# GpSimd's last expert splits in one go behind the attention units, and the last norm's roots behind them

## What was changed

The order of GpSimd's instructions behind the last attention unit: the wait for the first gates is dropped, all 13 remaining operations of `rest` come at once, and the roots of pair 1's last norm come last. `go_on(rest, 4 * E)` runs `rest` to its end. No other engine's program changes.

```diff
                 if 5 <= u < 2 * UNITS - 4:
                     go_on(rest, 1)
-            go_on(rest, 7)
-            pool.wait_ge(d_gate, 1)
-            go_on(rest, 3)
+            go_on(rest, 4 * E)
             invert(NORM_D, 1)
-            go_on(rest, 4 * E)
```

## The computation

```python
x = x + L1_xattn(layernorm(x), ctx)          # 16 heads of 64
# L1_ffn on xn = layernorm(x):
gates = softmax(xn @ Wg + bg)                # 8 experts
g = gates * (one-hot of the two best);  g = g / sum(g)
h = gelu(einsum('btd,edh->bteh', xn, W1) + b1)      # 128 -> 512, every expert
eo = einsum('bteh,ehd->bted', h, W2) + b2           # 512 -> 128
x = x + einsum('bte,bted->btd', g, eo)
```

## Baseline

| what | before |
|---|---|
| measured time, median of 3 (lowest to highest) | 130.89 us (130.41 to 130.91) |
| the profiled execution: its own time / span of the slowest core | 130.66 us / 128.8 us |
| busy: PE, ACT, DVE, POOL | 119.6 (93%), 105.4 (82%), 95.9 (74%), 69.3 us (54%) |
| granted TensorE clock | 1.0 on all cores |
| GpSimd scaling of one expert's matrix (L313, L316), one | 0.62 us |
| end of GpSimd's 7 operations behind the last unit | 81.55 us |
| 78 to 98 us: PE waits for DVE L1280 | 1.3 us in two waits, the longest 1.1 us |
| 96 to 127 us: PE busy | 30.36 of 31.00 us |

### Profiler output for the unedited kernel

One profiled execution on the slowest core, in us unless ns is written; L12 is line 12 of the kernel. 1 busy time (PEld: TensorE's weight loads), 2 busy tenths in 40 slices (PEclk: granted clock), 3 DMA queues, 4 the chain that ended last, 5 costly groups with the idle time before them and its releaser, 6 DMA issues.

```text
span 128.8 us, 3294 instructions; the slowest of 8 cores (128.2 to 128.8 us)
## 1 busy us (share of the span) xinstructions
PE 119.6 (93%) x1162; PEld 93.5 (73%) x1162; DVE 95.9 (74%) x290; ACT 105.4 (82%) x299; POOL 69.3 (54%) x91
## 2 busy tenths in 40 slices
PE   6997999799999999999999989999969999999992
PEld 2375544365356676888888778999869999999992
DVE  0667998495762898678767975879897896857783
ACT  4168967798789983999999985999959999999940
POOL 2008898799569973797979689393940000000000
PEclk9999999999999999999999999999999999999999
DMA  3993079989600000000000000000000000100001
GB/s 108 176 298 148 17 172 275 307 258 369 252 1 3 5 0 0 0 0 8 0 3 5 0 0 0 5 0 0 5 0 0 5 3 0 48 0 0 5 0 41
DMA packets 4420, 8.10 MB, mean 63 GB/s; under 512 B 620, under 2 KB 1460, under 8 KB 4404
## 3 DMA queue, kind: packets, MB, share of 16 engines
q1 hardware_dynamic: 4404, 7.89, 21.0%
HBM read 7.63 MB, written 0.26 MB: 61 GB/s over the span
## 4 chain that ended last, share of the span: by engine, by line
PE 73%; DVE 13%; POOL 5%; issue 5%; ACT 3%; DVEq 0%; POOLq 0%
PE ps L629 6%; PE ps L587 6%; PE ps L679 5%; PE ps L681 5%; PE ps L680 5%; PE ps L598 5%; PE ps L635 5%; PE ps L612 5%; PE ps L637 5%; PE ps L636 5%; PE ps L451 5%; PE ps L530 4%; DVE work L1066 3%; PE ps L556 3%; DVE top L1056 2%
## 5 line engine op out<-in xcount | busy, mean ns | idle before, releaser
L904 ACT ACTIVATE pr<-ps,nmax 128x128 f32<-128x128 f32 x64 | 22.8, 388 | 3.7 <-DVE nmax L1150 3.6
L403 POOL TENSOR_TENSOR pr<-pr,prec 128x512 f32<-128x512 f32 x16 | 16.6, 1040 | 7.0 <-DVE prec L1158 7.0
L962 ACT ACTIVATE kT<-ps,cols_sb 128x256 f32<-128x256 f32 x44 | 17.2, 474 | 2.8 <-PE ps L637 2.5
L635 PE MATMUL ps<-xhi,w1hi 128*128 128x256 f16 x64 | 17.4, 273 | 0.0
L636 PE MATMUL ps<-xlo,w1hi 128*128 128x256 f16 x64 | 17.4, 273 | 0.0
L637 PE MATMUL ps<-xhi,w1lo 128*128 128x256 f16 x64 | 17.4, 273 | 0.0
L1264 DVE TENSOR_TENSOR kT<-kT 128x1024 f16<-128x1024 f32 x10 | 13.0, 1301 | 4.7 <-ACT kT L976 4.7
L679 PE MATMUL ps<-w2hi,kT 128*128 128x128 f16 x88 | 15.3, 219 | 1.2 <-DVE vA L1280 1.1
L681 PE MATMUL ps<-w2hi,kT 128*128 128x128 f16 x88 | 15.3, 219 | 0.0
L680 PE MATMUL ps<-w2lo,kT 128*128 128x128 f16 x88 | 15.3, 219 | 0.0
L904 ACT ACTIVATION_READ_ACCUMULATOR pr<-ps,nmax 128x1 f32 x64 | 14.6, 228 | 0.0
(11 more groups left out here) (165 smaller groups left out, 338.0 us busy)
## 6 DMA issues: line engine op xcount, KB each, us to landing
w1raw<-w SPq DMA_DIRECT2D x8, 256.0 KB, 8.4
w2raw<-w SPq DMA_DIRECT2D x8, 256.0 KB, 9.4
wk_sb<-wk SPq DMA_DIRECT2D x1, 512.0 KB, 6.8
wv_sb<-wv SPq DMA_DIRECT2D x1, 512.0 KB, 8.8
wq_sb<-wq SPq DMA_DIRECT2D x1, 512.0 KB, 8.7
wo_sb<-wo SPq DMA_DIRECT2D x1, 512.0 KB, 10.2
wa_sb<-wa SPq DMA_DIRECT2D x2, 192.0 KB, 5.5
rows_sb<-rows SPq DMA_DIRECT2D x1, 320.0 KB, 8.0
```

Of the source, the lines that this page charges most:

```text
L403: pool.tensor_tensor(pv, pv, prec[:, u % 4, :].unsqueeze(2).to_broadcast([P, 4, P]), ALU.mult).then_inc(c_norm, 1)
L635: pe.matmul(dst, wh, ah, start=True, stop=False)
L904: ins = act.activation(blk(pr[:, u % 4, :], a), blk(bank(u % 4), a), ACT.Exp, scale=-1.0, bias=nmax[:, u % 4, a:a + 1], accum_out=psums[:, ...
L962: act.activation(hid[s % 3][:, c, :], bank(L1[c])[:, 0:HALF], ACT.Gelu, scale=1.0 / W1SCALE, bias=cols[:, C_MB1 + k:C_MB1 + k + 1]).then_i ...
```

## Forecast, written ahead of the run

TensorE was taken to bound the expert stage's first steps. A new stop of about 2.3 us, less the 1.08 us stop that goes, made the kernel 1.2 us longer: 131.9 us, range 130.1 to 133.0.

## Measured

Run time stayed within half a per cent, up by 0.31%.

The changed kernel takes 131.17 us against 130.76 us for the kernel before in the same runs (medians): ratio 1.0031, 95% interval 1.0017 to 1.0045. It is slower by about 0.4 us, clear of the noise and a third of what was forecast. Three of the nine runs of the changed kernel, in which some cores had a lower TensorE clock (about 0.83), took 145 us; they are left out of the ratio, and the median of the other six is 131.12 us.

A forecast was written before the change was run, and what follows sets the result against it.

The forecast's parts named there:

- The stop that would go: TensorE's 1.08 us idle before layer 2 of step 3 goes, because the normalisation runs alone and the combination comes earlier.
- That the two engines exclude each other: In the first expert steps GpSimd and VectorE hold each other up: a 1.15 us subtraction takes 2.14 beside a residual split.
- how much one engine's queue costs the other: From 81.55 us, GpSimd's 5.8 us and one 1.23 us split follow one another; the second split ends near 89.6 us.
- The cost term: TensorE, ready for the second split at 87.27 us, stops for about 2.3 us.
- this reading: Small operations slip in between two GpSimd operations, cutting the 1.2 us loss to about half a microsecond.
- the gap before the gates stood in for the collision: GpSimd's idle 2.39 us before 83.94 us, removed by the change, stood in for its collision with VectorE's splits and gates.

## Afterwards

### Why the prediction was right in direction and wrong in size

The forecast was slower, 131.9 us in a range of 130.1 to 133.0, with a chance of 0.62 on slower. Measured were 131.17 us against 130.76: a loss, and within the wide range, but of 0.4 us where about 1.2 was worked out. The mechanism, two engines that hold each other up, was right; the price put on it was not.

**The main cause of the outcome.** The expert stage, from TensorE's first expert matmul to its last, runs in 16 steps; in each, layer 2 waits for VectorE's residual split of the hidden layer (the lower fp16 half) and for the combination, which adds the gated result of the step two before. With all of GpSimd's remaining operations back to back, the last expert's three, now ahead of the roots of the last norm's variances, hold up VectorE's gate operations, and TensorE is late by 1.68 us at layer 2 of step 2. The same three no longer hold up the last norm's normalisation, and this gives back 1.16 us at step 3. The difference is the measured loss: the stage is 0.5 us longer on every core (49.34 us and not 48.83 on the slowest). Both halves stood alone. With the last expert's three operations nearly left out of the kernel before, the kernel took 129.53 us and the stage 47.71 us, 1.12 us less than before: that is the gain. With the wait for the gates dropped and only these three left behind the roots, layer 2 of step 2 started as early as before, 1.68 us earlier than after the change, with the same late first split: so the price is that of the three operations in their new place, and not of the first split. With GpSimd's last six operations nearly left out the kernel took 129.16 us, with no stop of TensorE in the stretch.

**The stop that would go.** The forecast took the whole idle time before layer 2 of step 3, 1.08 us, as the gain, from a normalisation that took 1.76 us beside a subtraction. That was right: it took 0.60 us after the change, and nearly leaving out the last expert's three operations gave 1.12 us.

**That the two engines exclude each other.** Right for all the meetings that made the result: a sum on 16 columns took 1.02 us after the change and 0.17 us with GpSimd's six operations nearly left out. One pair that did not exclude each other is told at the end. By the Trainium skill, page "SBUF — State Buffer", section "Who interferes with whom", a VectorE instruction with two SBUF inputs contends with a GpSimd instruction that reads SBUF, and so does one in a 2-port performance mode; one with at most one SBUF input outside those modes does not. The trace agrees: the combinations, which have one input in PSUM, took 0.60 us for two beside the subtractions and without them.

**The step that failed: how much one engine's queue costs the other.** The forecast let every gate operation wait for one GpSimd operation, so that GpSimd's whole 5.8 us and one split of 1.23 us would follow one another and the second split would end near 89.6 us, 2.3 us too late for TensorE. It ended at 88.03 us, and layer 2 of step 1 was late by 1.11 us, half of that. Two things were overestimated. The small operations come in independent pairs, and after one hold-up both of a pair slip in: the two scalings of the gates took 0.64 us together, the two products 0.57. And the second split reached the gap between two subtractions first, at 86.82 us, so that GpSimd's last one waited (2.23 us and not 1.16) behind it; the forecast had every such meeting end in GpSimd's favour. An estimate: had the split lost this meeting, it would have ended near 89.2 us (88.0, where the subtraction alone would end, and 1.2), so this one meeting is most of the error. GpSimd's last subtraction met the gates' next operation (1.13 us and not 0.17) instead, which made the combination late and brought TensorE's lateness to 1.68 us at step 2; the forecast's sum had nothing for this, so its errors cancelled in part. The cost term was 1.7 us, not 2.3, and against some 1.1 us of gain the sum is 0.5 and not 1.2 us. The forecast named this reading (half a microsecond, if small operations slip in between) and did not take it as the likeliest.

**That the gap before the gates stood in for the collision.** The forecast took the idle time of GpSimd while it waits for the gates as what spares the kernel the collision. That was wrong. With the wait for the gates dropped and the last three operations left behind the roots, the kernel took 129.73 us, 0.9 us less than before: GpSimd then waits 4.12 us for the variances, and the gates pass undisturbed in that time. With the wait kept and the roots last it took 131.05 us, no better than the whole change. What costs is the last expert's three operations ahead of the roots, not the absence of a wait.

### What to carry to other kernels

Where two engines exclude each other, read each long duration against the same instruction elsewhere, put the two timelines side by side, and count by the meetings rather than by the sum of the work: here a small operation lost what was left of the other engine's operation, and two independent ones that stood together lost it only once. Filler work of one engine should lie where the other waits for a third engine or works from PSUM; a wait that seems idle may be what keeps it there, and the test is to move the filler behind another wait. Here the better order was one that the change did not try: no wait for the gates, and the last three operations still behind the roots. A gain and a loss of over a microsecond each left a result of 0.3% here, so take both apart before calling a change neutral.

### What the runs showed that was not expected

The roots (a power on 128 x 2 elements) took 1.82 us before, 1.81 us after, and 1.82 us in the kernel before with the last expert's three operations nearly left out. They took 0.69 us with the wait for the gates dropped and the last three operations behind them. Each figure is the same on all eight cores. In all four a residual split starts 0.05 to 0.06 us behind the roots by the records (90.19 and 90.25 us before, 90.07 and 90.13 us in the last), and in the last the split takes its usual 1.21 us as well, while they overlap. With no split beside them the roots take 0.69 us too, in the two other kernels. So two such operations did run side by side in one kernel and not in three, and the picture of one engine holding up the other for the whole length of its operation does not describe this pair. What decides between 0.69 and 1.82 us stays open. In that kernel about 0.7 us of the gain hangs on it, by the estimate that roots of 1.82 us would put the start of the normalisation that much later. The 1.68 us that the change costs at step 2 does not, since that step needs nothing from the roots.
